# Three query groups per key load, experts' first output halves early in attention, and slots scattered during the projections

## The edit

- Query groups 0, 1 and 2 of a head pair now follow one another and share one load of three key groups; before, groups 0 and 1 shared one load of two and group 2 had a load of its own. Key loads are 16 instead of 24.
- The first 18 expert tiles are turned (gathered, transposed, copied) twice: first for output half 0 alone, and again at the end for output half 1. The 21 other tiles are turned once. Half 0 needs 8 of the 16 weight blocks; these 8 are cast during the projections (7 blocks were before). The 8 others are cast from step 8 to step 102.
- Expert pieces are spread over steps 48 to 344 (rounds 24 to 172), and B and O pieces over steps 412 to 632 (rounds 206 to 316).
- 22 of the 32 scatters of slots move from the first rounds of attention into the last tiles of the projections.
- The planner's costs and credit rule, the buffers, the last rounds, the order of the loads at the start of the output stage, and where the weight addresses are computed change with it. `PAIRED` is 32, which leaves rounds of two steps for all units.

```diff
 
 WE_BASE = 16512
 
-CH_FROM, CH_TO = 96, 206
-O_FROM, O_TO = 238, 316
+CH_FROM, CH_TO = 48, 344
+O_FROM, O_TO = 412, 632
 ROWS_IN = 12
-
-T_COST, MM_COST, PAIR_FIXED, PAIR_COL = 0.58, 0.2275, 0.055, 0.000417
+HALF_FIRST = 18
+PAIRED = 32
+
+T_COST, MM_COST, PAIR_COL, SWITCH = 0.45, 0.218, 0.000417, 0.095
+PAIR_S, PAIR_A = 0.012, 0.024
 
 RT_DD, RT_MK, RT_GD, RT_PRE, RT_IDX, RT_END = 12, 13, 19, 21, 34, 37
...
@@ -112,32 +115,55 @@
 
 
     NQ = C2 * NQG
-    units = ([(qg, w) for w in range(C2) for qg in range(2)]
-             + [(2, w) for w in range(C2)] + [(3, w) for w in range(C2)])
+    units = ([(qg, w) for w in range(C2) for qg in range(3)]
+             + [(3, w) for w in range(C2)])
     shapes = []
     for n in range(NQ):
         qg = units[n][0]
         for kn in range(8 * (qg + 1)):
...
     LAG, NPAT = 6, 8
     steps_in = [8 * (qg + 1) for qg, w in units]
     first = [sum(steps_in[:n]) for n in range(NQ)]
     end = [first[n] + steps_in[n] for n in range(NQ)]
-    start_of = {first[n] // 2: n for n in range(NQ)}
-
-    z_of = {(end[n] - 1 + LAG) // 2: n for n in range(NQ)}
-
-
-
-    load_of = [n // 2 if n < 2 * C2 else n - C2 for n in range(NQ)]
-    NL = 3 * C2
-    kv_groups = [2 + ld // C2 for ld in range(NL)]
-    kv_base = [0, 0, 4096, 8192, 12288, 0, 4096, 8192, *[0, 8192] * 8]
+    NPAIRED = PAIRED
+
+
+
+    s_at, a_at = [], []
+    for n in range(NQ):
+        size = 2 if n < NPAIRED else 3
+        for i in range(first[n], end[n], size):
+            s_at.append(range(i, min(i + size, end[n])))
+    NB = len(s_at)
+    NPB = end[NPAIRED - 1] // 2
+    for b in range(NB + 1):
+        if b < NPB - 1:
+            a_at.append(range(max(0, 2 * b - LAG), max(0, 2 * b - LAG + 2)))
+        elif b < NPB + 1:
+            done = 2 * NPB - 8 + 4 * (b - NPB + 1)
+            a_at.append(range(done, done + 4))
+        else:
+            a_at.append(s_at[b - 1])
+    def round_at(step):
+        return next(b for b in range(NB) if step in s_at[b])
+
+    start_of = {b: shapes[s_at[b][0]][0] for b in range(NB)
+                if shapes[s_at[b][0]][1] == 0}
+
+    z_of = {b: shapes[i][0] for b in range(NB + 1) for i in a_at[b]
+            if i + 1 in end}
+
+
+
+    load_of = [n // 3 if n < 3 * C2 else n - 2 * C2 for n in range(NQ)]
+    NL = 2 * C2
+    kv_groups = [3 + ld // C2 for ld in range(NL)]
+    kv_base = [None, *[0, 6144] * 3, 0, *[8192, 0] * 4]
 
     def kv_after(ld):
 
...
@@ -146,13 +172,20 @@
                   kv_base[ld] < kv_base[m] + 2048 * kv_groups[m]]
         return max(n for n in range(NQ) if load_of[n] == max(before))
 
+    turns = ([(k, (0,)) for k in range(HALF_FIRST)]
+             + [(k, (0, 1)) for k in range(HALF_FIRST, NTILE)]
+             + [(k, (1,)) for k in range(HALF_FIRST)])
+    NM = len(turns)
     chunks = [("T", 0, 0)]
-    for k in range(NTILE):
-        chunks.append(("H", k, 0))
-        if k + 1 < NTILE:
-            chunks.append(("T", k + 1, 0))
-        chunks.append(("H", k, 1))
+    for m in range(NM):
+        if m + 1 < NM:
+            chunks.append(("T", m + 1, 0))
+        for half in turns[m][1]:
+            chunks.append(("H", m, half))
+        if len(turns[m][1]) == 2 and m + 1 < NM:
+            chunks[-3:] = [chunks[-2], chunks[-3], chunks[-1]]
     NLAST = len(chunks)
+    halves = [ch[1:] for ch in chunks if ch[0] == "H"]
     chunks += [("B", rc, half) for rc in range(2) for half in range(2)]
     for rc in range(ROWS_IN):
         chunks += [("O", rc, 0), ("O", rc, 1)]
...
@@ -428,12 +480,17 @@
         CNT, TL, TS, TEND = (f32(sb2, 26512 + 16 * i, NE) for i in range(4))
         TX = f32(sb2, 26576, NTILE)
 
-        kv = [we[5] if ld == 0 else sb2 for ld in range(NL)]
+        def kv_place(ld, group):
+            if ld == 0:
+                return ((we[11], 2048 * group) if group < 2
+                        else (sb2, 12288))
+            return sb2, kv_base[ld] + 2048 * group
+
         qT = [sb2[:, 17408 + 512 * i:17920 + 512 * i] for i in range(4)]
         pat = [sb2[:, a:a + 1024]
                for a in (*range(19456, 26624, 1024), 16384)]
...
         def load_kv(E, ld):
-            if ld > C2 // 2:
+            if ld > 2:
                 E.wait_ge(s_av, end[kv_after(ld)])
-            n = kv_groups[ld]
-            E.dma_start(
-                out=kv[ld][:, kv_base[ld]:kv_base[ld] + 2048 * n]
-                .rearrange("p (g c) -> p g c", g=n),
-                in_=kv_d[0:n, ld % C2].rearrange("g p c r -> p g (c r)")
-            ).then_inc(s_kv[ld % C2], 16)
-
-        def wait_first_stores(E):
-
+            if ld == C2:
+                for i in range(2, 6):
+                    E.wait_ge(s_zout[i], 16 * (ZEARLY // 6))
+            load_kv_groups(E, ld, 0, kv_groups[ld], s_kv[ld % C2])
+
...
@@ -606,11 +672,14 @@
             E.dma_start(out=zsp_d[w, :, qg * 512:(qg + 1) * 512],
                         in_=zst[i]).then_inc(s_zout[i], 16)
 
-        def store_rows(E, k):
-            for half in range(2):
-                wait_chunk(E, chunk_no["H", k, half])
-            E.dma_start(out=y_d[k * 128:(k + 1) * 128, :], in_=yst[k % 2]
-                        ).then_inc(s_yo[k % 2], 16)
+        def store_rows(E, m):
+            k, parts = turns[m]
+            for half in parts:
+                wait_chunk(E, chunk_no["H", m, half])
+            lo, hi = 512 * parts[0], 512 * parts[-1] + 512
+            E.dma_start(out=y_d[k * 128:(k + 1) * 128, lo:hi],
+                        in_=yst[m % 2][:, lo:hi]
+                        ).then_inc(s_yo[m % 2], 16)
 
         def z_place(E, n):
             qg, w = units[n]
...
@@ -742,10 +817,13 @@
                         load_rope(E, g + 2)
 
 
+            wait_stores(E, NG - 2)
+            E.wait_ge(s_vout[1], 16 * ((RC // 2 + 1) // 3))
+            E.wait_ge(s_vm, 2 * RC)
+            load_kv_groups(E, 0, 2, 3, s_kvl[0])
             E.wait_ge(s_var, NKQ)
-            E.wait_ge(s_kst[0], 16 * (NKQ // 4))
-            load_kv(E, 2)
-            copy_at = {100 + 8 * rc: rc for rc in range(ROWS_IN)}
+            load_kv_groups(E, 1, 2, 3, s_kvl[1])
+            copy_at = {round_at(140 + 16 * rc): rc for rc in range(ROWS_IN)}
             for b in range(len(chunk_at)):
                 if b - 1 in z_of and z_of[b - 1] < NZ:
...
@@ -755,16 +833,10 @@
                         load_q(E, n + 3)
                 for rc in freed_at.get(b, []):
                     load_xc(E, rc + 4)
-                if b == 8:
-                    for i in range(1, 4):
-                        E.wait_ge(s_kst[i], 16 * (NKQ // 4))
-                    E.wait_ge(s_vout[1], 16 * (RC // 2 // 3))
-                    load_kv(E, 3)
-                if b == 20:
+                if b == round_at(20):
                     wait_projections(E)
-                    E.wait_ge(s_vm, 2 * RC)
-                    load_kv(E, 4)
-                if b == CH_FROM - 24:
+                    load_kv(E, 2)
+                if b == round_at(CH_FROM - 12):
                     E.wait_ge(s_sca, 16 * 2 * RCO)
                     E.dma_start(
                         out=sidx[:, :].rearrange("p (k o) -> p k o", o=2),
...
@@ -1674,18 +1770,28 @@
                     dve_last_rows(E, rc, half)
 
         def cast_block(E, j):
-            E.dma_start(out=we[j][:, :].rearrange("p (s c) -> p s c", s=4),
-                        in_=we_d[j].rearrange("s p c -> p s c")
-                        ).then_inc(s_we, 16)
-
-        def gather_rows(E, k):
-            if k >= 2:
-                E.wait_ge(s_mt, k - 1)
+            E.dma_start(
+                out=we[half_area[j]][:, :].rearrange("p (s c) -> p s c", s=4),
+                in_=we_d[j].rearrange("s p c -> p s c")
+            ).then_inc(s_we[j // KI], 16)
+
+        def gather_rows(E, m):
+            k = turns[m][0]
+            if m >= 2:
+                E.wait_ge(s_mt, m - 1)
             E.indirect_dma_start(
-                out=xs[k % 2], out_offset=None, in_=xn_d[:, :],
+                out=xs[m % 2], out_offset=None, in_=xn_d[:, :],
                 in_offset=bass.IndirectOffsetOnAxis(
                     ap=sidx[:, 2 * k:2 * k + 1], axis=0)
-            ).then_inc(s_xg[k % 2], 16)
+            ).then_inc(s_xg[m % 2], 16)
+
+        def scatter_slots(E, i):
+            E.indirect_dma_start(
+                out=slot_d[:, :],
+                out_offset=bass.IndirectOffsetOnAxis(
+                    ap=idx[:, i:i + 1], axis=0),
+                in_=tokid[:, 2 * i:2 * i + 2],
+                in_offset=None).then_inc(s_sca, 16)
 
         def gather_sum(E, rc, second):
...
@@ -1745,6 +1851,8 @@
                         ).then_inc(s_small, 16)
             E.dma_start(out=eb_sb[0:NE, :], in_=eb_d[:, :]
                         ).then_inc(s_small, 16)
+            late = [n for n in range(NT) if tiles[n] > (NGO + 1, "K", 1)]
+            scatter_at = {n: i for i, n in enumerate(late)}
             for n in range(NT):
                 g, kind, q = tiles[n]
```

(127 more changed lines are left out.)

173 lines of the change are left out of this document (97 added, 76 removed).

## The computation

```python
xn = layernorm(x)                                  # x: (4, 4096, 1024)
# attention, 16 heads of 64
q, k = rope(rmsnorm(xn @ Wq.T + bq)), rope(rmsnorm(xn @ Wk.T + bk))
v = xn @ Wv.T + bv
pattern = square(q @ k.T / 64) * causal            # no softmax
s = xn + (pattern @ v) @ Wo.T
# 8 experts (1024 -> 1024), the best two of each row
logits = xn @ gate_w.T + gate_b
gate_score = softmax(top2(logits))
ffn = sum_e gate_score[e] * (xn @ expert_w[e] + expert_b[e])
out = x + s * silu(ffn)
```

## The kernel as it stood

| | before |
|---|---|
| time, median of 3 runs | 1115.79 us (1114.95 to 1190.49) |
| span of the profiled execution, slowest core | 1118.3 us (cores: 1105.9 to 1118.3) |
| granted TensorE clock, mean, dies 0 and 1 | 0.935, 0.939 |
| TensorE busy (matmuls) | 929.2 us, 83% |
| VectorE, ScalarE, GpSimd busy | 651.7, 677.5, 425.1 us |
| DMA bytes, all queues | 196.81 MB |
| attention starts at | about 394 us |

### Its profile

One profiled execution on the slowest core, in us unless ns is written; L12 is line 12 of the kernel. 1 busy time (PEld: TensorE's weight loads), 2 busy tenths in 40 slices (PEclk: granted clock), 3 DMA queues, 4 the chain that ended last, 5 costly groups with the idle time before them and its releaser, 6 DMA issues.

```text
span 1118.3 us, 20697 instructions; the slowest of 8 cores (1105.9 to 1118.3 us)
## 1 busy us (share of the span) xinstructions
PE 929.2 (83%) x5698; PEld 352.7 (32%) x5784; DVE 651.7 (58%) x1011; ACT 677.5 (61%) x831; POOL 425.1 (38%) x384
## 2 busy tenths in 40 slices
PE   0808989898999965667879999999999778888985
PEld 0404444444445421222223333333333222222222
DVE  2429798989996553557634333343444545566665
ACT  3324646464455254568855666676667897868890
POOL 3215555565566764200011221221221415425466
PEclk9958999999999986679899999999999999989998
DMA  9992626354789999999364465656553999978973
GB/s 181 221 230 80 195 85 189 106 163 100 180 193 199 193 147 148 169 175 160 112 178 145 145 213 194 199 184 215 185 191 113 253 317 239 232 181 158 230 147 94
DMA packets 99881, 196.81 MB, mean 176 GB/s; under 512 B 14888, under 2 KB 50856, under 8 KB 99584
## 3 DMA queue, kind: packets, MB, share of 16 engines
q0 software_dynamic: 31120, 84.23, 36.2%
q1 hardware_dynamic: 60272, 78.49, 26.3%
q10 hardware_dynamic: 8384, 32.77, 9.2%
HBM read 163.21 MB, written 63.77 MB: 203 GB/s over the span
## 4 chain that ended last, share of the span: by engine, by line
PE 61%; DMA 13%; DVE 8%; issue 7%; ACT 5%; SPq 5%; another core or an unknown queue 0%; POOL 0%; DVEq 0%; ACTq 0%; POOLq 0%
PE ps L1004 12%; PE ps L819 12%; PE ps L932 10%; PE ps L865 10%; PE ps L951 9%; DMA s_we<-yslots,s_idx 5%; PE ps L967 3%; DMA s_sb<-qsp 3%; ACT s_sb L1193 2%; DVE s_sb L1547 2%; DMA yslots<-s_sb 2%; DMA xnrows<-s_sb 2%; PE ps L989 2%; SPq L692 1%; DMA yslots<-s_early 1%
## 5 line engine op out<-in xcount | busy, mean ns | idle before, releaser
L1193 ACT ACTIVATE s_sb<-ps 128x1024 bf16<-128x1024 f32 (+2 forms) x490 | 425.3, 919 | 175.8 <-PE ps L932 162.7
L932 PE MATMUL ps<-s_sb 64*128 64x512 bf16 (+3 forms) x1232 | 199.7, 373 | 80.3 <-ACT s_sb L1193 28.2
L951 PE MATMUL ps<-s_sb 128*64 128x512 bf16 (+3 forms) x1232 | 182.3, 378 | 3.7 <-ACT s_sb L1215 1.6
L819 PE MATMUL ps<-s_we 128*128 128x512 bf16 x747 | 174.6, 385 | 3.0 <-ACT s_we L1144 1.2
L1004 PE MATMUL ps<-s_we,s_sb 128*128 x589 | 162.1, 384 | 7.1 <-issue 3.7
L1547 DVE CAST s_sb<-ps 128x1024 bf16<-128x1024 f32 x78 | 94.8, 1216 | 97.2 <-PE ps L932 95.6
L932 PEld LDWEIGHTS ps<-s_sb 64*128 64x128 bf16 x1232 | 55.1, 94 | 225.0 <-issue 219.6
L865 PE MATMUL ps<-s_we 128*128 128x512 bf16 x496 | 119.0, 395 | 2.1 <-DVE s_we L1347 0.7
L1779 POOL TENSOR_TENSOR s_sb<-s_we 128x512 bf16<-128x512 f32 x64 | 80.4, 1277 | 89.7 <-DVE s_we L1347 89.6
L1347 DVE SCALAR_TENSOR_TENSOR s_we<-ps,s_bkT,s_we 128x512 f32<-128x512 f32 x128 | 88.7, 744 | 33.5 <-ACT s_sb L1164 33.0
L819 PEld LDWEIGHTS ps<-s_we 128*128 128x128 bf16 x768 | 73.9, 99 | 89.6 <-issue 8.3
(11 more groups left out here) (134 smaller groups left out, 929.0 us busy)
## 6 DMA issues: line engine op xcount, KB each, us to landing
s_we<-x SPq DMA_DIRECT2D x44, 512.0 KB, 10.0
s_we<-we POOLq DMA_DIRECT2D x16, 1024.0 KB
s_sb<-kvsp ACTq DMA_DIRECT2D x8, 2048.0 KB, 15.5
s_sb<-kvsp ACTq DMA_DIRECT2D x8, 1536.0 KB, 16.6
yslots<-s_sb POOLq DMA_DIRECT2D x20, 512.0 KB
yslots<-s_early POOLq DMA_DIRECT2D x19, 512.0 KB
s_we<-rope SPq DMA_DIRECT2D x8, 1024.0 KB, 11.6
kvsp<-s_sb SPq DMA_DIRECT2D x32, 256.0 KB, 10.0
```

Of the source, the lines that this page charges most:

```text
L819: mm = E.matmul(ptri[n % 3][:, eo * 512:(eo + 1) * 512], w[c // 4][:, c % 4 * D + ki * 128: c % 4 * D + ki * 128 + 128], xnT[g % 2][:, ki ...
L932: mm = E.matmul(bank(slot[i][0] + u)[:, off:512], kv[load_of[n]][64 * u:64 * u + 64, at:at + 128], qT[n % 4][64 * u:64 * u + 64, off:512], ...
L951: mm = E.matmul(pz[64 * u:64 * u + 64, off:512], kv[load_of[n]][:, at + u * 64:at + u * 64 + 64], pat[i % NPAT][:, u * 512 + off:(u + 1) * ...
L1193: E.activation(both_heads(pat[i % NPAT], off), pair(i, off), AF.Square).then_inc(s_act, 1)
```

## Forecast, written ahead of the run

TensorE was taken as bound only in the middle, 600 to 850 us. Behind 394 us, 575 us of work plus 109 us lost (20, 12, 15, 20, 42) made 684 us, hence 1078 us, range 1046 to 1110.

## Measured

Slower: a run takes 3.7% more time than it did.

The changed kernel takes 1156.97 us (median, 1156.3 to 1158.63) and its time is 1.0369 times that of the kernel before (95% interval 1.032 to 1.0417): slower by 3.7%, where 1078 us was forecast.

A forecast was written before the change was run, and what follows sets the result against it.

The forecast's parts named there:

- the full-clock work behind the projections: Behind 394 us: 564 us of full-clock TensorE work before the change, 575 us with the added tile turnings.
- The 18 added turnings: Expert tiles turned a second time: 11 us more TensorE work, from 24.0 us for 39 tiles.
- 20 us lost before round 24: Start of attention, before expert pieces: 20 us stay lost because nothing can be filled in there.
- a late query load: Start of attention: 12 us stay lost to a query load, read as a 36.29 us wait before the change.
- Fewer bytes of keys in all: Key loads in attention: cut from 36 to 28 MB, at first from 1 MB for 12 rounds to 1.5 MB for 24.
- gathers that stand behind casts: Early expert pieces: 15 us lost as gathers stand behind casts of the late weight blocks, which now overlap them.
- the way to the other side: Gathers share GpSimd's queue with eight late casts; TensorE holds, added turning and copies eat the 38 us gained: 1115 us.
- the rest of the filled stretch: Attention filled with expert pieces: 20 us lost, for the 4% that this stretch also loses.
- the last stretch: End of the kernel: 42 us lost, with expert rows still returning from HBM and ScalarE busy 197.38 of 268 us.
- a fuller start to keep the clock up: Early attention: expert pieces put there fill TensorE's waits and keep its clock up; no separate size given.

## Looking back

### Why the prediction was wrong

The main cause of the outcome: eight casts of expert weight blocks are issued from 413 to 546 us, in the first 150 us of attention, while, new with the change, the first expert tiles are gathered, and they hold up these gathers and a key load. With these casts alone left out (and the second output halves taken with the first halves' weights) the kernel took 1119.81 us, 1.0024 times the time before, against 1.0369 for the change as it is. This prices the casts in the changed kernel. The kernel before had nine casts beside the start of attention, but no gathers there, and was not run without them. The second cause is the load of z (the attention output that the output rows need), which stops TensorE near 880 us: with the output window alone begun at step 476 instead of 412 the ratio was 1.0203. With both edits it was 0.9802.

Taken from the other side: with the expert and output windows of before and no tile turned twice, all else as changed, the ratio was 1.0073. The early expert window with the second turnings adds 1.3 points to that (1.0203) and the early output window 1.7 more (1.0369). Each ratio has an interval of about half a point to either side.

The prediction added up the work of TensorE and the time that it would lose, behind the projections. Measured against it, in us: work 567 instead of 575; lost before round 24 (step 48) 54 instead of 32; lost to step 144 35 instead of 15; lost to step 344 9 instead of 20; lost from there to the end 97 instead of 42. These differences make 78 of the 79 us between 1078 and 1157. The steps in their order:

- It put the full-clock work behind the projections at 575 us. Right: the windows of the changed kernel give about 567. The 18 added turnings were put at 11 us; the transposes of expert tiles took 36.6 us instead of 24.0.
- It left 20 us lost before round 24 and 12 us of a late query load. Wrong, 32 against 54. It called the query load of the kernel before a wait of 36.29 us; that was the length of the load in the chain, while TensorE stood 5.7 us for it on that core (0 to 35 us over the cores, median 21). That wait shrank to 6 us at most, but a key load took its place, with 22 to 39 us (median 31): the third key group of the first head pair is issued by SyncE at 419.65 us, behind stores of values that it waits for from 392 us, and lands 31.6 us later. Fewer bytes of keys in all did not make the first ones come sooner. Without the casts in attention this load was issued no earlier but landed in 15.1 us, and step 24 came at 429 instead of 445 us; a median wait of 15 us was left.
- It gave 15 us to gathers that stand behind casts. The mechanism was named, both as a term and as the way to the other side; its size is the first step that failed. The stretch from step 48 to 144 lost 35 us (131 us for 96 us of full-clock work), and as many matmuls took 107 us without the casts. TensorE's own waits for gathered rows are only 17.3 us of it; another part is the clock, 0.90 in this stretch (0.87 from 463 to 530 us and 0.92 from 530 to 594) against 1.00 without the casts.
- It gave 20 us to the rest of the filled stretch, after the 4% that the kernel before seemed to lose there. Better than forecast: from step 144 to 344 it lost about 9 us in 226, at clock 0.99. Part of those 4% was a gap in the trace: the kernel before shows 1527 matmuls to 1556 weight loads from 600 to 850 us, and the 29 missing records, at 0.38 us each, are an estimated 11 us of work.
- It gave 42 us to the last stretch. Wrong, and the largest miss: from step 344 on 97 us were lost (93 when the stretch is cut finer, as for the two figures at the end of this step), of them only 7 before step 412, near which the prediction's last stretch began. The forecast carried over what the kernel before had there, expert rows coming back from HBM. But the output window now begins at step 412, and z of the third query group is complete only after step 384, in round 195: its store takes 9.4 us, its load 28.9 us in the chain, at a DMA share of 0.99, behind 12 gathers and with copies of x and key loads under way. Nothing of this was in the sum. It cost 17 to 19 us (903 against 884 us at step 432 when the window began later). TensorE stood 17.3 us for z also with the windows of before, where GpSimd issued z's loads at 884.6 us behind 12 gathers of expert rows instead of at 870.3 us behind 3; what this new order of loads costs in the change was not run alone. Even without the casts and with the later output window the last stretch is far from 42: it lost some 73 us in 316, at ScalarE busy about 250 us; the kernel before lost 65 in its 264. The prediction thus took 22 us off here, from the 64 it had read for the kernel before, for which it had no row.
- It expected a fuller start to keep the clock up. Right in kind, and shown by the kernel without casts (1.00 from step 48 to 144), but it needs the transfers to be there in time.

Engine work as the cause was not borne out: with the planner's old costs, and 38 squares fewer on ScalarE, the ratio was 1.0441. TensorE's waits for ScalarE did grow in the last stretch (from 15.8 us in 264 to 35.5 us in 335, on the profiled cores), and how much of that could be won back was not tried. Nor were the second turnings taken out alone.

One page bears on the main cause. The Trainium skill, "DMA: Bandwidth & Descriptors", section "Issuing engines are not separate DMA queues", says that transfers started by any engine end up on the same 16 DMA engines and interleave. The runs here agree: leaving out casts that GpSimd issues brought a key load that SyncE issues from 31.6 to 15.1 us. By this rule a load is priced by all that is under way beside it, not by the queue it stands in; the prediction had looked for the casts only in GpSimd's own queue.

Still open: whether the gathers lose more by standing behind the casts in one queue or by the sharing of the engines. No run separates the two; the DMA share was 0.66 on average from step 48 to 144. Leaving the casts out also took 8 MB (bf16) of writes out of the kernel and gives half of the expert output the wrong weights, so it is the price of the casts where they lie, not a version that could be used. Beginning the expert pieces after the last cast, at step 120 instead of 48, was no way out: the ratio was 1.0411, since TensorE then stood 11.4 us for the first gathered rows and the early steps ran bare again.

### What to carry to other kernels

Before filling idle time of an engine with work moved forward, list the transfers that this work needs and price them in the stretch where they now land; if the DMA share there is already 1.0, as it was from 394 to 510 us in the kernel before, the idle time was a wait for transfers, and more work that needs transfers does not fill it. Where a window is moved forward, move forward also what is loaded ahead of it (slot table, rows, z), counted in microseconds of the stretch ahead and not in steps: 8 to 12 bare steps are 6 to 8 us, a loaded transfer took 18 to 30. Read what a transfer costs from the engine's own waits and not from its length in the chain of waits: a query load of 36.3 us there was a wait of 5.7 us on that core. Removing the stops one at a time and then together tells whether their prices add: the two edits gave 3.4 and 1.7 points alone and 5.7 together.

### What the runs showed of the hardware

A small load suffered beside the casts too: the slot table, 39 KB, took 5.0 us to land without casts in attention, 6.8 us in the changed kernel, 10.1 us before the change, and 18.2 us when it was issued at 505.9 us with the last casts under way. Two stores of values, 512 KB each, took a median of 55.4 us to land beside the casts, 39.7 us with those casts left out. The granted clock of the profiled cores was 0.65 to 0.68 in the first stretch, where TensorE was busy 22.9 of 69 us or 25.1 of 53 us, and 1.00 in the stretch that followed in the kernel without casts, where expert pieces kept it busy 101 of 107 us.
